# Gated attention scores from the split parts, in three products over 32 partitions, instead of restacked operands

### What is the reference?

```python
a = layer_norm(audio_kv, ln_gamma, ln_beta)                  # 375 x 512
Q = (hidden_states @ Wq.T).reshape(Tt, 16, 32)               # Tt = 112
K = (a @ Wk.T).reshape(375, 16, 32)
V = (a @ Wv.T).reshape(375, 16, 32)
scores = einsum('thd,shd->hts', Q, K) * 32 ** -0.5
attn = softmax(where(mask, scores, -inf))
out = einsum('hts,shd->thd', attn, V).reshape(112, 512) @ Wo.T
return hidden_states + tanh(gate) * out
```

### What does the change do?

The stacked tensors `k_s2` and `q_s2`, the twelve transfers, the eight pick matmuls and the four copies into `q_s2` are taken out, and so are the selection columns for them. A gated score is now made by `product` in three matmuls over the head's own 32 partitions, from `qm_h`, `qm_l`, `km_h`, `km_l`. It waits for the queries' low part and for the low part of the keys of its own group. The last block-end step b2/3 holds 10 parts of fills instead of 18; head m/0 holds 8 instead of 5, and heads 1 to 12 hold 2 each (before: heads 1 to 9 two, head 10 one).

```diff
-    amount |= dict(zip([("b2", k) for k in range(4)], (6, 12, 6, 18)))
-    amount |= {("m", s): 2 for s in range(1, 10)} | {("m", 0): 5, ("m", 10): 1}
+    amount |= dict(zip([("b2", k) for k in range(4)], (6, 12, 6, 10)))
+    amount |= {("m", s): 2 for s in range(1, 13)} | {("m", 0): 8}
...
-        k_s2 = alloc(m, "k_s2", [96, 4, 4 * KEYS], F32R)
-        q_s2 = alloc(m, "q_s2", [96, 4, 4 * L], F32R)
...
-        for k in range(7, 12):
+        for k in range(7, len(UNITS)):
             load(k)
 
-        sp.wait_ge(fill_low, DC + 4)
-        for j in range(4):
-            for part, src in enumerate((km_h, km_l, km_h)):
-                sp.dma_start(k_s2[32 * part:32 * part + 32, j, :].bitcast(F32),
-                             src[32 * j:32 * j + 32].rearrange("p t k -> p (t k)").bitcast(F32)).then_inc(km_stacked, 16)
-        for k in range(12, len(UNITS)):
-            load(k)
...
-                    for j in (0, 2):
-                        act.wait_ge(qm_stack, j + 1)
-                        act.activation(q_s2[:, j], Q_BANK[j][0:96, 0:4 * L], ACT.Copy).then_inc(qm_scalar, 1)
...
-        def stack_gated():
-            pe.wait_ge(mq_lo, 1)
-            for j in range(4):
-                stack(Q_BANK[j][0:96, 0:4 * L], slice(32 * j, 32 * j + 32), (qm_h, qm_l), [slice(c, c + 96) for c in PICK_M], qm_stack)
...
                 if h == 0:
-                    pe.wait_ge(km_stacked, 16 * 12)
-                    pe.wait_ge(qm_scalar, 2)
-                    pe.wait_ge(qm_vector, 2)
+                    pe.wait_ge(mq_lo, 1)
+                if j == 0:
+                    pe.wait_ge(fill_low, DC + 1 + t)
                 if h >= 2:
                     pe.wait_ge(max_ready, G - 1)
-                pe.matmul(SB[G % 2][0:L, 0:KEYS], q_s2[:, j, t * L:(t + 1) * L], k_s2[:, j, t * KEYS:(t + 1) * KEYS],
-                          start=True, stop=True).then_inc(s_ready, 1)
+                rows_j, cols_t = slice(32 * j, 32 * j + 32), slice(t * L, (t + 1) * L)
+                product(SB[G % 2][0:L, 0:KEYS], [((qm_h[rows_j, cols_t], qm_l[rows_j, cols_t]), (km_h[rows_j, t], km_l[rows_j, t]))])\
+                    .then_inc(s_ready, 1)
...
-                    else:
-                        stack_gated()
...
-                    for j in (1, 3):
-                        vec.wait_ge(qm_stack, j + 1)
-                        vec.tensor_copy(q_s2[:, j], Q_BANK[j][0:96, 0:4 * L]).then_inc(qm_vector, 1)
```

More of the change, by code:

```diff
@@ L40 @@
 NVEC = 162
-PICK_Q, PICK_K, PICK_M, PICKS = (0, P), (2 * P, 3 * P), (4 * P, 4 * P + 96), 4 * P + 192
+PICK_Q, PICK_K, PICKS = (0, P), (2 * P, 3 * P), 4 * P
 VAT = [0, 128, 240, 336, 416, 512, 624, 752]
@@ L310, in build_program @@
     (xT_landed, x_landed, vec_landed, rows_landed, mask_landed, mask2_landed, bv_landed, wide_v_landed,
-     gate_landed, pick_landed, pick_made, nat_landed, km_stacked, delta_stored, delta_landed, stored) = sems(
+     gate_landed, pick_landed, pick_made, nat_landed, delta_stored, delta_landed, stored) = sems(
          "xT_landed x_landed vec_landed rows_landed mask_landed mask2_landed bv_landed wide_v_landed "
-         "gate_landed pick_landed pick_made nat_landed km_stacked delta_stored delta_landed stored")
+         "gate_landed pick_landed pick_made nat_landed delta_stored delta_landed stored")
     stage_landed = sems("stage_landed0 stage_landed1")
@@ L321, in build_program @@
      q_lo, s_ready, max_ready, exp_done, inverse, scaled, pt_ready, pt_hi, pt_lo, o_ready, recip_made, inv_spread,
-     inv_turned, inv_copied, k_stack, q_stack, stacked_scalar, stacked_vector, qm_stack, qm_scalar,
-     qm_vector, og_made, og_hi, og_lo, out_ready) = sems(
+     inv_turned, inv_copied, k_stack, q_stack, stacked_scalar, stacked_vector, og_made, og_hi, og_lo, out_ready) = sems(
          "gk_ready kg_made kg_hi kg_lo gv_ready vg_made v_high v_made turned xt_hi xt_lo rows_ready q_ready q_hi "
          "q_lo s_ready max_ready exp_done inverse scaled pt_ready pt_hi pt_lo o_ready recip_made inv_spread "
-         "inv_turned inv_copied k_stack q_stack stacked_scalar stacked_vector qm_stack qm_scalar "
-         "qm_vector og_made og_hi og_lo out_ready")
+         "inv_turned inv_copied k_stack q_stack stacked_scalar stacked_vector "
+         "og_made og_hi og_lo out_ready")
     (bo_added, y_made, stat_made, moment_made, var_ready, rstd_ready, centred, rows_made, mq_ready, mq_hi, mq_lo,
@@ L1677 @@
             pick[p, low + 64 * b + 16 * low_part + d] = 1
-        pick[p, [PICK_M[0] + p % 32, PICK_M[0] + 32 + p % 32, PICK_M[1] + 64 + p % 32]] = 1
     maps = []
```

### What did one profiled run look like?

The page is one execution under the profiler, slowest core; times in us unless marked ns, Lnnn a source line. Parts: engine busy times, 40 slices in busy tenths (PEclk is TensorE's granted clock), DMA queues, the critical chain, the costliest instruction groups (busy, mean ns, idle before and its releaser), DMA issues.

```text
span 492.5 us, 7366 instructions; the slowest of 8 cores (484.7 to 492.5 us)
## 1 busy us (share of the span) xinstructions
PE 419.4 (85%) x2308; PEld 349.6 (71%) x2308; DVE 354.2 (72%) x741; ACT 301.8 (61%) x742; POOL 239.4 (49%) x235
## 2 busy tenths in 40 slices
PE   1775999897999939989898799798888899998497
PEld 1564888766888738867677688687767778975375
DVE  5456897648966528964888898877479877786671
ACT  3454998648973419755866567464285646586282
POOL 5003470397001406144876688657376747456420
PEclk9987999998999969999999999999899998998699
DMA  8891050225000674222455534424224534242240
GB/s 182 249 228 54 0 173 1 86 87 203 25 1 1 153 205 135 94 87 85 167 175 161 191 134 171 172 86 170 86 87 171 209 104 172 85 172 86 86 172 19
DMA packets 10570, 60.67 MB, mean 123 GB/s; under 512 B 1522, under 2 KB 2559, under 8 KB 4516
## 3 DMA queue, kind: packets, MB, share of 16 engines
q1 hardware_dynamic: 10004, 57.44, 35.7%
q10 hardware_dynamic: 528, 2.77, 1.8%
HBM read 57.65 MB, written 0.25 MB: 118 GB/s over the span
## 4 chain that ended last, share of the span: by engine, by line
PE 44%; DVE 25%; ACT 11%; DMA 8%; issue 7%; SPq 4%; POOL 1%; ACTq 0%; DVEq 0%
PE bank L911 16%; DVE w_l L1302 10%; PE bank L968 10%; PE bank L965 6%; PE bank L1072 5%; DMA wide_v_b<-wide_v 4%; ACT w_h L623 3%; DMA k_raw<-pick 3%; ACT probs L678 2%; SPq L479 2%; PE bank L1039 2%; DVE probs L1354 1%; DVE neg_max L1357 1%; DMA k_s<-km_h 1%; PE bank L1118 1%
## 5 line engine op out<-in xcount | busy, mean ns | idle before, releaser
L497 POOL TENSOR_TENSOR w_l<-stage,w_h 128x512 fp32r<-128x512 f32 x79 | 111.1, 1416 | 106.0 <-ACT w_h L623 103.5
L1302 DVE TENSOR_TENSOR w_l<-stage,w_h 128x512 fp32r<-128x512 f32 x117 | 113.8, 1019 | 24.9 <-ACT w_h L623 24.7
L623 ACT ACTIVATE w_h<-stage 128x512 fp32r<-128x512 f32 x167 | 94.1, 623 | 18.2 <-DMA stage<-w 10.8
L1072 PE MATMUL bank<-ident,probs 112*125 112x112 f32 (+1 forms) x336 | 57.9, 282 | 11.9 <-DVE probs L1365 3.8
L1072 PEld LDWEIGHTS bank<-ident,probs 112*125 112x125 f32 (+1 forms) x336 | 48.9, 182 | 24.8 <-ACT probs L678 9.9
L678 ACT ACTIVATE probs<-probs,neg_max 112x375 f32<-112x375 f32 x80 | 48.4, 605 | 15.8 <-DVE neg_max L1354 15.6
L559 POOL TENSOR_TENSOR v_l<-v_raw,v_h 126x384 fp32r<-126x384 f32 x32 | 36.9, 1152 | 42.0 <-ACT v_h L727 42.0
L1354 DVE CUSTOM_DVE_ANT_0 probs<-bank,mask_b 112x375 f32<-112x375 f32 x80 | 43.3, 544 | 15.2 <-PE bank L1050 8.6
L554 POOL TENSOR_TENSOR k_l<-k_raw,k_h 128x376 fp32r<-128x376 f32 x32 | 39.6, 1241 | 12.0 <-ACT k_h L720 12.0
L965 PE MATMUL bank<-ctx_h,w_l 128*128 128x376 f32 x128 | 31.1, 355 | 5.2 <-DVE k_raw L1431 5.2
L1371 DVE TENSOR_TENSOR pt_l<-bank,pt_h 125x336 fp32r<-125x336 f32 x64 | 32.2, 504 | 3.7 <-ACT pt_h L696 3.7
(11 more groups left out here) (228 smaller groups left out, 1077.4 us busy)
## 6 DMA issues: line engine op xcount, KB each, us to landing
stage<-w SPq DMA_DIRECT2D x47, 1024.0 KB, 5.2
rows_b<-rows ACTq DMA_DIRECT2D x4, 672.0 KB, 5.6
stage<-w SPq DMA_DIRECT2D x4, 512.0 KB, 10.4
k_s<-km_h SPq DMA_DIRECT2D x8, 188.0 KB, 7.7
k_s<-km_l SPq DMA_DIRECT2D x4, 188.0 KB, 7.7
ctx_raw<-ctxT SPq DMA_DIRECT2D x2, 375.0 KB, 7.6
k_raw<-nat SPq DMA_DIRECT2D x1, 750.0 KB
rows_b<-rows SPq DMA_DIRECT2D x1, 672.0 KB, 18.3
```

The lines of the kernel that those rows point to most:

```text
L497: pool.tensor_tensor(unit_parts(name)[1][:, c], raw, unit_parts(name)[0][:, c], ALU.subtract).then_inc(w_lo_pool, 1)
L623: act.activation(unit_parts(name)[0][:, c], stage[UNIT[name] % 2][:, c], ACT.Copy).then_inc(w_hi_scalar, 1)
L1072: last = pe.transpose(T[G % 2][0:n, c * L:(c + 1) * L], probs[:, G % 4, c * n:(c + 1) * n], ident[0:L, 0:L])
L1302: vec.tensor_tensor(unit_parts(name)[1][:, c], stage[UNIT[name] % 2][:, c], unit_parts(name)[0][:, c], ALU.subtract).then_inc(w_lo_vector, 1)
```

### How fast was the old version?

| what | value |
|---|---|
| timed runs, median (of 3) | 496.09 us |
| span of the profiled execution, slowest core | 492.5 us |
| spans of the eight cores | 484.7 to 492.5 us |
| TensorE busy / weight loads | 419.4 us (85%) / 349.6 us (71%) |
| VectorE / ScalarE / GpSimd busy | 354.2 / 301.8 / 239.4 us |
| chain that ended last | PE 44%, DVE 25%, ACT 11%, DMA 8% |
| 166.0 to 173.0 us: TensorE busy, granted clock, DMA share | 6.62 of 7.00 us, 1.00, 0.99 |
| 173.0 to 180.4 us: the same | 0.00 of 7.40 us, 0.73, 1.02 |
| 180.4 to 206.0 us (gated heads): the same | 24.47 of 25.60 us, 0.88, 0.38 |
| k_s<-km transfers | 12 of 188 KB, 7.7 us from issue to landing |

### Faster or slower?

The kernel now needs 0.68% more time.

| | before | with the change |
|---|---|---|
| timed runs, median | 496.21 us (4 runs, 495.35 to 496.76) | 498.94 us (4 runs, 498.41 to 500.0) |
| ratio, 95% interval | | 1.0068 [1.0044, 1.0091] |
| profiled execution: its own time, span of the slowest core | not recorded, 492.5 us | 498.41 us, 496.6 us |
| spans of the eight cores | 484.7 to 492.5 us | 486.1 to 496.6 us |
| TensorE busy | 419.4 us | 434.0 us |

What follows compares the result with a forecast made beforehand. TensorE was taken to set the pace while heads carry fills, VectorE in the last heads. The terms -8.2 - 2.0 + 5.4 - 1.9 + 1.8 = -4.9 us gave 491.2 us, range 487.0 to 495.5.

Steps and rivals of the forecast that it cites:

- the wait for the transfers and the query restacking: Before the first gated score: TensorE's 7.60 us idle and 0.6 us of restacking queries go, 8.2 us removed.
- a score's two further matmuls: In the gated heads: 32 more matmuls at 0.17 us each, 5.4 us added, paid in full where heads carry fills.
- The rival of the prediction: Gated scores: each 32-partition matmul takes about 0.4 us, kernel 502 us; slower by over 0.2% had chance 0.09.
- more time at full clock: In the heads after the removed gap: TensorE, at 0.88 clock on average before, gains about 2 us.
- new waiting for the value banks: Inside the heads: ScalarE and VectorE empty banks between softmax work before next fills start, about 1.8 us added.
- hidden in the last heads: Last heads, paced by VectorE: added matmuls and some moved fills fit into TensorE's idle time, about 1.9 us back.

### Why was the prediction wrong?

In this part "fills" are the parts of later projections that are dealt out into the heads, and "the stretch" is the time from the first matmul of the gated block's query rows to the first of its output product.

The main cause of the outcome: with the eight moved fills, TensorE waits 1.83 us in head 1 for a value bank, and around the end of that wait its clock falls to half for 3.4 to 17.1 us. With the fills alone put back where they were, everything else as changed, the kernel took 490.82 us (0.9890 of before, interval 0.9852 to 0.9928) instead of 498.94. With one 2.2 us wait of TensorE added to that, it took 502.20 us (1.0117, 1.0048 to 1.0185). The second cause is the price of the scores, which was put at little more than half of what it is.

Point by point:

- The prediction took off 8.2 us for the wait for the transfers and the query restacking. Right. With the fills back in place the scores began 7.9 us after the queries were turned, before 14.7 to 17.8 us: 8.8 us less in the median.
- It priced a score's two further matmuls at 0.17 us each, 5.4 us in all. This step failed: that is little more than half of the cost. A head with fills went from 1.71 to 2.34 us, so 0.63 us a head and 10 us for sixteen. With three matmuls over 128 partitions a head took 2.05 us: those 0.34 us are the count. The other 0.29 us are the shape: one matmul over 32 partitions in place of one over 128 made a head 0.28 us longer (1.99 for 1.71 us), because the weight load no longer ran ahead on entering and leaving it. The rival of the prediction, 0.4 us for each short matmul, didn't occur: 0.40 us is paid once, from the turned probabilities to the score, and inside a score the matmuls start 0.17 us apart once under way (0.27 after the first).
- It took off about 2 us for more time at full clock. This step failed too, and it is the one that turned the sign: the scores alone bring the sum from -4.9 to -0.3 us. The gap that brings the low clock was thought to be gone; the prediction itself counted a new wait of 1.8 us, and didn't ask what it does to the clock. Before, a core spent 6.8 to 10.2 us at half clock, part of it idle (on core 0, 6.1 us of it at work, by the clock of 0.88 over 25.6 us, so 3.1 us lost). With the change it was 3.4 to 17.1 us, nearly all at work: 1.7 to 8.5 us lost.
- It added about 1.8 us of new waiting for the value banks. Right to a tenth, 1.82 to 1.84 us on all cores, though no row was given for the size. The last to be ready was ScalarE's copy of the bank, behind a part of the turned probabilities and a weight, and VectorE's step followed it.
- It took some 1.9 us as hidden in the last heads. Borne out: with the fills back, the time from first score to output product was 37.2 us against 32.5, so 4.7 more; 10 us of matmuls less 3.1 of clock leave 2.2 hidden. Moving the fills cost little by itself: with the change, the stretch less the wait and the loss of clock is 48.3 to 49.2 us, against 48.9 with the fills back; with six of the eight moved, at full clock, it was 50.5, of which 0.8 were a wait.

So that the prediction's 491.2 us are nearly the time of the kernel with the fills left in place (490.82 us) is chance. There the scores cost 4.6 us more than forecast, and against that stood 1.8 us of waiting that didn't come, about 1 us more won by the clock, and 0.9 us in the terms for the removed wait and the hidden part.

Why the half clock lasts so differently from core to core is open. What is narrowed down is where the long stretches come: with the same fills moved and scores over 128 partitions, TensorE even waited longer (2.37 us with three matmuls, 3.05 us with one), and yet the half clock lasted 3.4 us at most. The long stretches therefore come from the scores over 32 partitions together with the wait; what in them keeps the clock down wasn't tried. As the time is that of the slowest core of eight, the longest stretch counts: the change's stretch had a median of 55 us, but 58.6 us on its slowest core.

### What carries over to other kernels?

When work is moved behind a stage that needs its buffers emptied by busy engines, look for the wait of TensorE that this opens, and price the clock behind it as well as the wait: here 1.83 us of waiting cost up to 8.5 us more. Here it was enough to leave two of the eight fills ahead of the heads, so that the bank in question was emptied before the softmax work: the clock stayed up. An operand of few partitions between tall ones costs more than its matmuls: compare three short ones not with three times the pace inside a run of equal shapes, but with the starts before and behind.

### What did the runs show of the hardware?

- Among heads with scores over 32 partitions, a wait of 1.83 us of TensorE, with nearly unbroken work on both sides, came with half clock on all eight cores; so did one of 2.2 us. One of 0.8 us brought it on none, and neither did one of 1.24 to 1.28 us behind the output product, in any of the kernels. It isn't a matter of the length alone: with scores over 128 partitions a wait of 2.37 us brought it on seven cores of eight, and one of 3.05 us on six.
- Once low, the clock can stay there while TensorE is busy without a gap: up to 17.1 us with three matmuls over 32 partitions in every head, and 23.0 us (core 1, of 23.9 at half clock) in the kernel with the added wait, but at most 3.4 us with matmuls over 128.
- A change between 32 and 112 or 125 partitions costs about 0.16 us on entering (0.40 against 0.24 us from start to start) and 0.11 us on leaving (0.36 against 0.25), since the weight load waits.
- The Trainium skill, page "TensorE: Matmul & The Clock Gate", section "Why this matters for your kernels", says that a single matmul over 32 rows takes the same time as one over 128. Between its like the trace agrees, 0.17 us from start to start; the change of shape comes on top.
